# A query tile of node 0 moved on TensorE and one of node 1 through HBM, with the order of all steps planned anew

**Profile.** The page is one execution under the profiler, slowest core; times in us unless marked ns, Lnnn a source line. Parts: engine busy times, 40 slices in busy tenths (PEclk is TensorE's granted clock), DMA queues, the critical chain, the costliest instruction groups (busy, mean ns, idle before and its releaser), DMA issues. The chain is left out here.

```text
span 237.7 us, 7497 instructions; the slowest of 8 cores (230.0 to 237.7 us)
## 1 busy us (share of the span) xinstructions
PE 218.8 (92%) x2828; PEld 176.6 (74%) x2828; DVE 159.5 (67%) x412; ACT 134.1 (56%) x300; POOL 60.7 (26%) x107
## 2 busy tenths in 40 slices
PE   6999499899999999999899997999999889989996
PEld 5787397797888857666587764776877677779995
DVE  4875536678979799799924496999549144256472
ACT  3499733444868652853888474969853606243300
POOL 5610225883602452520711840000000020000000
PEclk9999769999999999999999999999999999999999
DMA  5797911472769758777169358500160000000000
GB/s 88 173 199 118 391 47 30 107 169 65 182 160 275 166 168 183 146 232 211 34 187 239 93 176 209 172 3 0 30 243 3 0 3 0 3 0 3 0 0 15
DMA packets 24979, 26.86 MB, mean 113 GB/s; under 512 B 13248, under 2 KB 19136, under 8 KB 24320
## 3 DMA queue, kind: packets, MB, share of 16 engines
q1 hardware_dynamic: 24832, 26.25, 43.3%
q10 hardware_dynamic: 112, 0.13, 0.2%
HBM read 20.02 MB, written 6.36 MB: 111 GB/s over the span
## 5 line engine op out<-in xcount | busy, mean ns | idle before, releaser
L1283 ACT ACTIVATE pt<-bank 128x512 f32<-128x512 f32 x112 | 57.9, 617 | 6.0 <-PE bank L1016 5.8
L1508 DVE TENSOR_REDUCE nm<-bank 128x1 f32<-128x512 f32 x88 | 55.5, 682 | 2.5 <-PE bank L990 2.3
L1016 PE MATMUL bank<-qaf,kaf 112*128 112x128 bf16 x480 | 33.5, 219 | 1.0 <-issue 0.3
L1016 PEld LDWEIGHTS bank<-qaf,kaf 112*128 112x128 bf16 x480 | 28.6, 97 | 6.3 <-issue 2.8
L1034 PE MATMUL bank<-pt,vf 128*32 128x128 f32 x896 | 30.5, 276 | 0.3 <-ACT pt L1283 0.3
L990 PE MATMUL bank<-kaf,qaf 96*128 96x512 bf16 x88 | 24.8, 380 | 1.9 <-issue 1.4
L1034 PEld LDWEIGHTS bank<-pt,vf 128*32 128x32 f32 x896 | 22.7, 109 | 4.3 <-issue 1.2
L1675 POOL TENSOR_TENSOR rstd<-ve,neghalf 128x1 f32<-128x1 f32 x11 | 6.1, 552 | 67.8 <-DVE ve L1337 54.8
L890 PE MATMUL bank<-q_consts 128*128 128x128 f32 x136 | 21.8, 288 | 0.4 <-DMA q_consts<-in_q_consts 0.4
L1511 DVE TENSOR_REDUCE ft<-bank 128x4 f32<-128x512 f32 x32 | 20.2, 683 | 2.3 <-PE bank L996 2.2
L1536 DVE RECIPROCAL rec<-bank 128x8 f32<-128x8 f32 (+1 forms) x20 | 4.4, 220 | 24.2 <-PE bank L1041 23.7
(11 more groups left out here) (192 smaller groups left out, 409.4 us busy)
## 6 DMA issues: line engine op xcount, KB each, us to landing
kaf<-k_parts SPq DMA_DIRECT2D x5, 768.0 KB, 6.1
edge<-in_f_edges SPq DMA_DIRECT2D x6, 384.0 KB, 14.7
wg<-in_moe_gate SPq DMA_DIRECT2D x8, 256.0 KB, 5.1
wu<-in_moe_up SPq DMA_DIRECT2D x8, 256.0 KB, 5.7
edge<-in_moe_down SPq DMA_DIRECT2D x8, 256.0 KB, 4.6
qaf<-q_parts SPq DMA_DIRECT2D x10, 192.0 KB, 4.3
k_parts<-kp SPq DMA_DIRECT2D x5, 384.0 KB, 3.1
k_parts<-kp SPq DMA_DIRECT2D x5, 256.0 KB, 3.7
```

Of the source, the lines that this page charges most:

```text
L1016: last = pe.matmul(bank[:, P * r:P * r + P], kk[0:KROWS, h, P * kt:P * kt + P], q[0:KROWS, h, :], start=True, stop=True)
L1283: act.activation(pt(s_)[:, :, :], bank[:, :].rearrange("p (a t) -> p a t", a=4), ACT.Exp, scale=float(DH[kind]) ** -0.5).then_inc(sems['ex ...
L1508: dve.tensor_reduce(m[:, h:h + 1], bank[:], AX.X, ALU.max, negate=True).then_inc(sems[read(s_)], 1)
```

**Timings so far.**

| | before |
|---|---|
| median of 3 runs | 238.08 us |
| the profiled execution, its own time | 239.43 us |
| span of its slowest core (core 0) | 237.7 us |
| spans of cores 0 to 7 | 237.7, 230.0, 231.7, 234.9, 230.0, 232.5, 236.9, 231.9 us |
| their mean granted clock | 0.986, 1, 1, 0.993, 1, 1, 0.993, 1 |
| TensorE matmul busy | 218.8 us (92%) |
| VectorE, ScalarE, GpSimd busy | 159.5, 134.1, 60.7 us |

**Reference program.**

```python
def block(x, ctx):                        # x: (2, 512, 128), ctx: (2, 77, 96)
    h = x + tanh(g_xattn[0]) * cross_attention(layernorm(x), ctx)    # 16 heads of 8
    n = {-1: layernorm(h)}
    for c in range(6):                    # six nodes, each attends to earlier ones
        q = ew[c,0] * (n[c-1]   @ We[eq] + be[eq])
        k = ew[c,1] * (n[ksrc]  @ We[ek] + be[ek])
        v = ew[c,2] * (n[vsrc]  @ We[ev] + be[ev])
        o = softmax((q @ Wq[c]) (k @ Wk[c])^T / 4) (v @ Wv[c]) @ Wo[c]   # 8 heads of 16
        n[c] = act_w[c] * o + q
    h = h + tanh(g_ffn[0]) * layernorm(n[5])
    # second layer: cross attention again, then a mixture of 64 experts (top 8) and a shared one
```

**Change tried.**

`FAST` exchanges (1, 1) for (0, 0): node 0's first query tile is moved by TensorE, and unit (1, 1)'s goes through HBM. In the scheduler's durations the read of one tile of keys is 3.2 us instead of 2.9, that of a query tile 2.9 instead of 2.3, and the load of a node's weights 2.2 instead of 4.6. `BY_DVE`, `X_BY_ACT`, `TURNS` and `LIFT` are new, so the order on every engine is another. `LIFT` is a table of some 480 numbers; one line of each side is shown.

```diff
--- before.py
+++ after.py
@@ -43,13 +43,13 @@
 TILE_KEYS = [('F', 0, t) for t in range(NT)]
 KEYS_BY_DMA = (0, 2)
 BY_DVE = [
-    ('ctxT', 'F', 0, 0), ('ctxT', 'F', 0, 1), ('ctxT', 'F', 0, 2), ('ctxT', 'F', 0, 3), ('ctxT', 'F', 1, 0), ('ctxT', 'F', 2, 3), ('ctxT', 'F', 4, 0),
-    ('ctxT', 'F', 5, 0), ('kx', 'F', 0, 1, 0), ('mT', 'F', 0, 3, 0), ('mT', 'F', 1, 0, 0), ('mT', 'F', 1, 1, 0), ('mT', 'F', 1, 2, 0),
-    ('mT', 'F', 2, 0, 0), ('mT', 'F', 2, 2, 0), ('mT', 'F', 5, 0, 1), ('otc', 'F', 0, 0), ('otc', 'F', 0, 2), ('otc', 'F', 1, 0), ('otc', 'F', 1, 1),
-    ('otc', 'F', 2, 2), ('otc', 'X', 0, 0), ('otc', 'X', 0, 1), ('prep', 1), ('prepB',), ('qx', 'F', 1, 1, 1), ('qx', 'F', 4, 0, 0), ('vb', 2),
-    ('xT', 'F', 0), ('xq', 1, 0),
+    ('ctxT', 'F', 0, 2), ('ctxT', 'F', 0, 3), ('ctxT', 'F', 1, 0), ('ctxT', 'F', 1, 1), ('ctxT', 'F', 1, 2), ('ctxT', 'F', 2, 3), ('ctxT', 'F', 4, 0),
+    ('ctxT', 'F', 5, 0), ('ctxT', 'X', 0, 0), ('ctxT', 'X', 0, 1), ('kx', 'F', 0, 1, 1), ('kx', 'F', 0, 3, 0), ('mT', 'F', 0, 2, 0),
+    ('mT', 'F', 0, 3, 0), ('mT', 'F', 1, 2, 0), ('mT', 'F', 1, 3, 0), ('mT', 'F', 2, 2, 0), ('mT', 'F', 3, 0, 0), ('mT', 'F', 4, 0, 1),
+    ('mT', 'F', 5, 0, 1), ('otc', 'F', 1, 0), ('otc', 'F', 1, 2), ('otc', 'F', 2, 0), ('otc', 'F', 2, 3), ('otc', 'X', 0, 0), ('otc', 'X', 0, 1),
+    ('otc', 'X', 0, 3), ('prep', 1), ('prep', 2), ('xT', 'F', 1), ('xT', 'F', 2), ('xT', 'X0', 1), ('xq', 0, 1), ('xq', 0, 3), ('xq', 1, 0),
 ]
-FAST = [(1, 1), (2, 0), (3, 0), (4, 0), (5, 0)]
+FAST = [(0, 0), (2, 0), (3, 0), (4, 0), (5, 0)]
 KEYS = [('X', 0, -1)] + TILE_KEYS + [('F', c, -1) for c in range(1, NN)] + [('X', 1, -1)]
 
 
@@ -64,7 +64,7 @@
 
 
 SCALED = [c for c in range(NN) if c]
-X_BY_ACT = [(0, 0, 0), (0, 0, 1), (0, 1, 0), (0, 1, 2), (0, 1, 3), (0, 2, 0), (0, 3, 0), (0, 3, 3), (1, 0, 0), (1, 0, 1)]
+X_BY_ACT = [(0, 0, 0), (0, 0, 3), (0, 1, 1), (0, 1, 2), (0, 1, 3), (0, 2, 0), (0, 2, 2), (0, 3, 0), (0, 3, 3), (1, 0, 0), (1, 0, 1)]
 HALVES = [(3, 0), (4, 0), (5, 0)]
 
 
@@ -250,9 +250,9 @@
             if by_pe:
                 work[('kx',) + k + (0,)], work[('kx',) + k + (1,)] = ([pe(1600), by(('kx',) + k + (g,), 512)] for g in range(2))
             else:
-                work[('kw',) + k], work[('kr',) + k] = [('SP', 1.4, 1.4), dma(2.0, 2.8) if w > 128 else dma(.6, 1.4)], [('SP', .4, .4), dma(4.4, 5.3) if w > 128 else dma(1.3, 2.9)]
+                work[('kw',) + k], work[('kr',) + k] = [('SP', 1.4, 1.4), dma(2.0, 2.8) if w > 128 else dma(.6, 1.4)], [('SP', .4, .4), dma(4.4, 5.3) if w > 128 else dma(1.3, 3.2)]
     for c in range(NN):
-        work['load_f', c] = [('SP', .9, .9), dma(1.25, 4.6)]
+        work['load_f', c] = [('SP', .9, .9), dma(1.25, 2.2)]
         work['prep', c], work['pn', c] = [('PE', .67, .95), by(('prep', c), 384) if c in SCALED else dve(384)], [pool(256)]
         if c in SCALED:
             work['pe', c] = [pool(384)]
@@ -267,7 +267,7 @@
             for g in range(2):
                 work['qx', 'F', c, t, g] = [pe(1600), by(('qx', 'F', c, t, g), 512)]
         else:
-            work['qw', 'F', c, t], work['qr', 'F', c, t] = [('SP', 1.4, 1.4), dma(.6, 1.35)], [('SP', .4, .4), dma(.8, 2.3)]
+            work['qw', 'F', c, t], work['qr', 'F', c, t] = [('SP', 1.4, 1.4), dma(.6, 1.35)], [('SP', .4, .4), dma(.8, 2.9)]
         attention('F', c, t)
         if c < NN - 1:
             work['wo', c, t] = [('PE', .44, .64), ('DVE', .26, .28)]
@@ -432,68 +432,67 @@
           ('load_f', 0): 6.7, ('load_sel', 'K'): 6.7, ('load_sel', 'Q'): 6.7, ('load_sel', 'R'): 6.7, ('bz',): 8.6, ('prep', 0): 14.5, ('prepb', 0): 14.5, ('xv', 1): 17.0, ('kb', 'X', 1, -1): 17.0}
 
 TURNS = [
-    ('F', 2, 0), ('F', 4, 0), ('F', 2, 1), ('F', 5, 0), ('F', 1, 1), ('X', 0, 0), ('F', 1, 3), ('X', 0, 3), ('F', 0, 2), ('F', 2, 3), ('F', 0, 0),
-    ('X', 0, 1), ('F', 1, 2), ('X', 1, 0), ('F', 0, 3), ('F', 2, 2), ('X', 0, 2), ('F', 1, 0), ('F', 3, 0), ('F', 0, 1),
+    ('F', 2, 1), ('F', 0, 2), ('X', 0, 3), ('X', 0, 0), ('F', 3, 0), ('F', 2, 3), ('F', 2, 0), ('X', 0, 2), ('F', 1, 3), ('F', 0, 1), ('F', 1, 1),
+    ('F', 0, 3), ('F', 5, 0), ('F', 1, 2), ('X', 1, 0), ('F', 4, 0), ('X', 0, 1), ('F', 1, 0), ('F', 2, 2), ('F', 0, 0),
 ]
 UNIT_STEPS = ('qx', 'qw', 'qr', 's', 'mp', 'mT', 'st', 'pv', 'otc', 'otT', 'ctxT')
 
 LIFT = {
-    'bz': 0.4, 'bz ': -20.1, 'ctxT': 25.8, 'ctxT F': 20.3, 'ctxT F 0 1': -25.9, 'ctxT F 0 2': -17.7, 'ctxT F 0 3': 2.7, 'ctxT F 1 0': -3.4,
...
+    'bz': 58.8, 'bz ': 10.2, 'ctxT': 12.6, 'ctxT F': 19.5, 'ctxT F 0 1': 50.4, 'ctxT F 0 2': -0.4, 'ctxT F 0 3': 31.1, 'ctxT F 1 0': -4.3,
...
 }
 WINDOW = 0.09
 SEED, NOISE = 3672, 0.5
```

More of the change, by code:

```diff
@@ L440 @@
 LIFT = {
[12 rows of a table removed]
-    'load_f 1': -37.2, 'load_f 2': 2.5, 'load_f 3': -81.2, 'load_f 4': -13.8, 'load_f 5': -8.6, 'load_moe': -5.5, 'load_moe ': 173.0,
[3 rows of a table removed]
-    'load_sel': -40.9, 'load_sel ': -2.2, 'load_sel K': 12.4, 'load_sel Q': -8.9, 'load_sel R': -2.8, 'load_sel_e': -1.8, 'load_sel_e ': -54.1,
[15 rows of a table removed]
-    'prep F5': 4.8, 'prepB': -51.7, 'prepB ': 30.3, 'prepT': 4.4, 'prepb': 3.7, 'prepb 0': -21.9, 'prepb 5': -15.2, 'prepb F0': -3.7, 'prepb F5': -3.7,
[23 rows of a table removed]
[12 rows of a table added]
+    'load_f 2': 2.2, 'load_f 3': 4.5, 'load_f 4': 0.4, 'load_f 5': 20.7, 'load_moe': 11.8, 'load_moe ': -1.1, 'load_moe 1': 27.5, 'load_moe 10': 4.6,
+    'load_moe 12': -1.0, 'load_moe 13': 1.9, 'load_moe 14': 5.2, 'load_moe 15': -5.9, 'load_moe 16': -6.7, 'load_moe 17': 13.4, 'load_moe 19': -1.9,
+    'load_moe 2': 0.6, 'load_moe 20': 1.7, 'load_moe 21': 62.8, 'load_moe 22': -2.1, 'load_moe 3': -125.1, 'load_moe 4': 6.7, 'load_moe 5': -7.4,
+    'load_moe 6': -4.9, 'load_moe 7': -23.7, 'load_moe 8': -2.5, 'load_moe 9': -7.5, 'load_sel ': 67.6, 'load_sel K': -2.9, 'load_sel Q': -0.7,
[16 rows of a table added]
+    'prep F5': -60.6, 'prepB': -0.6, 'prepB ': 34.3, 'prepT': -5.7, 'prepT ': 26.4, 'prepb 0': 26.6, 'prepb 5': 29.1, 'prepb F0': -1.6, 'prepb F5': 0.1,
[22 rows of a table added]
 }
```

**Outcome.** Run time went up by 2.2%.

The changed kernel took 245.23 us (median of 4 runs, 242.53 to 254.7) beside 238.15 us. The ratio of after to before is 1.0216, 95% interval 1.014 to 1.0292: slower by about 5 us, outside the forecast range. The ratio leaves out executions that the chip disturbed, so it is smaller than the quotient of the two medians. The profiled execution took 244.12 us.

A forecast was written before the change was run, and what follows sets the result against it. TensorE was taken to bound the core from 48 us, with idle time in the opening. Saving 1.5 us late and adding 1.5 us early, about 1 covered by earlier scores, gave some -1 us: 237.3 us, range 234.2 to 240.6.

The forecast's parts named there:

- The amount of work hardly changes: TensorE's work: one query tile comes to 24 TensorE matmuls, another goes to HBM; tiles moved by TensorE stay five.
- The first keys leave about 1 us earlier once the query transfer is gone: Opening: first query tile's parts hold the DMA-issuing queue until 41.66 us; keys, ready at 40.62 us, could leave earlier.
- The swap saves 1.5 us late, 1 us in all: Unit (1, 1) gives back 1.5 us of TensorE time late, where slack is little; in all some -1 us.
- The sum: 1.5 us saved late, 1.5 us added early, about 1 covered by an earlier start of the scores: some -1 us.
- I expect about the same losses, as nothing in the swap touches them: Opening: the 2.6 us wait for ScalarE near 27 us and 2.0 us of lowered clock stay about the same.
- The way to the other side: Opening: in-order engine reaches a weight product before its load lands; two or three waits of about 1 us bring 240.3 us.

**Why the prediction was wrong.**

The main cause of the slowdown is the place of one step. The new order has TensorE multiply node 1's weights 12 steps earlier than before, ahead of their arrival. The engine goes through its order step by step, so the cross attention work behind that step waits too. Put at that place in the kernel before, with nothing else touched, the step gave 241.6 to 244.0 us in five runs where the kernel before had 235.5 to 241.5 us in seven, with 3.5 us of idle time between 18 and 30 us where there had been 0.4. In the changed kernel, moved later on its own, it gave 1.0122 (1.0044 to 1.0199) of the kernel before in place of 1.0216 (1.014 to 1.0292), which by itself is not clear of noise; moved later together with the former order of three loads, it gave 1.0008 (0.9961 to 1.0055).

Point by point:

- "The amount of work hardly changes": right, 2828 matmuls in both.
- The first keys leave about 1 us earlier once the query transfer is gone: right. They waited 1.1 us for the issuing queue before (core 0) and 0.03 us after (core 3).
- The swap saves 1.5 us late, 1 us in all: wrong. From 72 to 100 us, where unit (1, 1) no longer needs TensorE, the median core's idle time rose from 0.5 to 2.7 us instead. The sum left out the wait for the transfer that takes the place of the 24 matmuls. That transfer was issued behind a 768 KB read of keys, and its own read could go out only 3.7 to 6.0 us after its last write had been issued (median 4.3 us over the cores, 4.6 us on the slowest). With the key read moved behind it, the same gap was 1.6 to 3.0 us (median 2.2), so about half of it was the key read. The Trainium skill, Perfetto Trace Analysis, section "DMA Instruction — HWDGE (DVE, Sync)", says that the semaphore update behind the last write can be surprisingly late when the write goes to HBM; the trace is in line with it, with the 2.2 us that remained, but does not separate that update from the write itself. Four of the eight cores waited 1.5 to 2.3 us for the transfer, the others not. Taking the key read out of its way removed that wait and did not help (1.019 against 1.0216, the intervals overlap): waits of 1.1 to 1.7 us came on four cores before the next units of node 1. How much of the rise is the swap's and how much the rest of the new order's was not separated, as no run made the swap alone. It is not what made the kernel slower by 2.2%: with the opening put right 72 to 100 us still idled 2.9 us and the time was level, though the median core's span stayed some 1.5 us longer.
- "I expect about the same losses, as nothing in the swap touches them": this is the step that failed. It is about the losses of the opening, and took the opening for untouched because the swap does not act there, though the order of every engine was new and the diff itself cut the planned load of a node's weights from 4.6 to 2.2 us. With that number the plan has node 1's weights at 20.1 us; they were on the chip near 23.4 us on the median core, and scaled 0.8 us later. Between 12 and 30 us the median core's idle time rose from 0.4 to 3.9 us. With 4.6 us put back the planner sets the product 13 steps later. The planner's own simulation, which has that number too, ends 1.0 us earlier for the changed kernel than for the one before (198.3 and 199.3 us).
- The way to the other side was named (a product of weights ahead of its load, two or three waits of 1 us, 240.3 us), and all outcomes slower by over 0.5% together were given 29%. Its mechanism was right, its size was not: single waits were up to 3.4 us in the changed kernel, and busy time at a lowered clock cost 1.4 us more on the median core. In the changed kernel one core, whose two waits for weights were 1.2 and 1.7 us, kept the full clock between 12 and 30 us; each of the other seven was granted 0.72 to 0.86 of it in its lowest stretch of 6 us there, and one of them (0.86) had waited no longer than 0.9 us at a time there. So the length of a wait does not tell alone whether the clock falls. The Trainium skill, TensorE: Matmul & The Clock Gate, section "Part 1: The HAM clock gate (the "warmup" mystery)", names two states for the array's clock, 1.2 and 2.4 GHz. The rows agree: a core that had waited 6.3 us was granted 0.53 as a mean over the 6 us around that wait's end, close to the lower of the two.

The order of three loads is the second half of the opening. With the 512 KB selection table directly behind node 0's weights instead of the 576 KB one, these weights came 1.8 us later in the changed kernel (15.1 against 13.3 us) and 2.5 us later in the kernel before. In the kernel before that alone cost nothing: it ran at 0.9963 (0.9916 to 1.001) with it. In the changed kernel with node 1's product moved later it mattered, 1.0122 (1.0044 to 1.0199) with the new order of loads and 1.0008 (0.9961 to 1.0055) with the former one, though these intervals just touch. Putting the former order of loads back while node 1's product stayed early gave 1.0316: TensorE saved its first wait, reached the second sooner, and the median core idled 5.8 us there (18 to 30 us) in place of 1.2. Two waits in a row on one path cannot be priced one by one; the last to end decides.

**What to carry to other kernels.**

When a static order is planned anew, compare what each in-order engine now reaches first with the time at which its data land in the trace, above all where a planned duration was shortened; a step that comes 10 places early stops everything behind it. Price a repaired wait together with the next one on the same path, and put the step back on its own before crediting or blaming the tables. Search tables belong to the durations that they were found with: one duration put back alone took the changed kernel from 1.0216 to 1.1092 of the kernel before, and the planner's own end time (219.9 instead of 198.3 us) would have told so before a run. Compare a wait on the median of all cores before calling it the cause: the two slowest cores alone pointed at 72 to 100 us.

**What the runs showed of the hardware.**

A load that is issued behind another can hold up the one ahead of it. Node 0's weights were issued first of these loads in every kernel, near 6 to 8 us, yet they were usable at 12.8 to 13.3 us with the query selection matrix next in the queue (five kernels) and at 14.7 to 15.8 us with the 16-partition selection table next (five others; medians of eight cores each). Node 1's weights moved the other way in the changed kernel, from 24.9 to 23.4 us, and from 24.1 to 22.8 us with node 1's product later. Which property of that load does it, its 16 partitions or its long rows, was not tested.
